# Two stacked graph attention layers: the next head's first three weight tiles made between the elus, kept in memory, and the softmax sum in column tiles

### What is the reference?

```python
def _gat_layer(x, src, dst, W, a_src, a_dst, b, heads, d_out, concat):
    h = (x @ W).reshape(N, heads, d_out)
    as_n = jnp.einsum('nhd,hd->nh', h, a_src)
    ad_n = jnp.einsum('nhd,hd->nh', h, a_dst)
    e = jax.nn.leaky_relu(as_n[src] + ad_n[dst], 0.2)
    e_max = jax.lax.stop_gradient(jax.ops.segment_max(e, dst, num_segments=N))
    ex = jnp.exp(e - e_max[dst])
    denom = jax.ops.segment_sum(ex, dst, num_segments=N)
    alpha = ex / (denom[dst] + 1e-16)
    out = jax.ops.segment_sum(alpha[:, :, None] * h[src], dst, num_segments=N)
    ...
# block 0: heads=8, d_out=96 then heads=1, d_out=768;  block 1: heads=4, d_out=512 then heads=1, d_out=768
x = _layernorm(x + layer2(elu(layer1(x))))      # twice, once for each block
```

### What was edited?

There are five parts.

- z by column tiles: in the second block the ones are 32 columns wide, and the four column parts of z (375, 375, 250 and 250 wide) go to four groups of 32 output partitions of one bank; z is turned by 3 products and not by 10 transposes, and ScalarE brings z out in 2 instructions and not in 3.
- The weights of tiles 0 to 2 of head k+1 are begun after the elu of chunk 1 of head k, around and after the elu of chunk 2. Their halves are made in one buffer (`kept_halves`), stored to memory (`kept`, 625 KB each) on SyncE's queue, and loaded by GpSimd's queue into their place once the last chunk has read it. For heads 1 and 2 these three loads stand in GpSimd's queue ahead of the load of x tile 2 for the next features.
- The remaining tiles go through three slots in place.
- The scaling jobs of the last weight matrix (`late_io`) run one place earlier.
- In the first block ScalarE takes exponentials 0, 1 and 2 of a head between the three copies of z and not behind them.

The diff, cut to what matters (`a_free` is moved and not changed):

```diff
...
     PIECES = [(0, 500), (500, 375), (875, 375)]
+    Z_PARTS = [(0, 375), (375, 375), (750, 250), (1000, 250)]
+    Z_COL = {c // P + i: 4 * i + j for j, (c, w) in enumerate(Z_PARTS) for i in range(w // P)}
     HALVES = [(0, FH + 1), (FH + 1, FH)]
...
     w2b_s = nc.dram_tensor("w2b_s", (128, KB, 2, F), F16, kind="Internal").ap()
+    N_KEPT = 3
+    kept = nc.dram_tensor("kept", (HB, N_KEPT, P, 2, N), F16, kind="Internal").ap()
     x1 = nc.dram_tensor("x1", (N, F), F32, kind="Internal").ap()
...
+        kept_halves = ring[:, 3, :].bitcast(F16).rearrange("p (l n) -> p l n", l=2)
         s_fill = sem("s_fill")
+        kept_stored = sem("kept_stored")
+        kept_in = [sem(f"kept_in{i}") for i in range(N_KEPT)]
         s_const = sem("s_const")
...
         LATE = [range(N_A + 2 * i, N_A + 2 * i + 2) for i in range(KB)]
-        LATE_AT = [LATE[i + 2] if i + 2 < KB else range(0) for i in range(KB)]
+        LATE_AT = [LATE[i + 3] if i + 3 < KB else range(0) for i in range(KB)]
         BESIDE_W = 5
...
         def stored_y(n):
...
             return [16 * len(range(i, n % T, 4)) + 16 * (n // T) * len(range(i, T, 4)) for i in range(4)]
+        def z_rows_in(n):
+            return 3 * min(n, HA) + 2 * max(n - HA, 0)
+        def a_free(eng, g, t):
...
         def pieces():
...
+            def load_kept(k):
+                for t in range(N_KEPT):
+                    a_free(pool, G1 + k, t)
+                    pool.wait_ge(kept_stored, 16 * ((k - 1) * N_KEPT + t + 1))
+                    pool.dma_start(ahl[0:P, :, t, :], kept[k, t]).then_inc(kept_in[t], 16)
             def arows(n, view, a_s, a_d, used):
...
                     n = k * T + i
+                    if k >= 2 and i == 2:
+                        load_kept(k - 1)
                     if n < 4:
...
             pool.wait_ge(lin_done, D2 + HB * T)
+            load_kept(HB - 1)
             pool.wait_ge(chunk_done, CC * (HB - 1))
...
                     sp.wait_ge(sub_done, subs(g))
-                    added(sp, 1)
+                    added(sp, min(g, HA))
                 sp.dma_start(p_b[:, :, :], p_rows[g].partition_broadcast(128)).then_inc(pb_in, 16)
...
             def store_h1(n, scratch, width, chunk):
...
                              hl_out[0:width, 1, :].rearrange("p (t n) -> p t n", n=P)).then_inc(h1_stored, 16)
+            def store_kept(k, t):
+                sp.wait_ge(lo_done, HL[G1 + k] * T + t + 1)
+                sp.dma_start(kept[k, t], kept_halves[0:P]).then_inc(kept_stored, 16)
...
             def store_turned(d):
...
             store_rows(G1 + 2, 2, 2)
+            late_io(LATE[2])
             for k in range(HB):
...
                     store_h1(n + c, h1s_1, 128, k * CC + c)
+                    if k + 1 < HB:
+                        for t in range(1) if c < CC - 2 else range(1, N_KEPT):
+                            store_kept(k + 1, t)
                     late_io(LATE_AT[k * CC + c])
...
             def z_step(n, t):
                 if t == 1:
-                    turn_z(n, CA)
+                    turn_z(n)
                 if 4 <= t < 7:
...
-            def turn_z(n, row):
-                pe.wait_ge(zi_done, 3 * (n + 1))
+            def turn_z(n):
+                pe.wait_ge(zi_done, z_rows_in(n + 1))
                 if n < HA:
...
                     pe.wait_ge(mt_used, rows(n + 1))
-                for t in range(T):
-                    last = nc.tensor.transpose(PS[0:P, 7, 2 * P + t:2 * P + t + 1], zb[row:row + 1, t * P:(t + 1) * P],
-                                               ident[row:row + 1, row:row + 1])
+                if n < HA:
+                    for t in range(T):
+                        last = nc.tensor.transpose(PS[0:P, 7, 2 * P + t:2 * P + t + 1], zb[CA:CA + 1, t * P:(t + 1) * P],
+                                                   ident[CA:CA + 1, CA:CA + 1])
+                else:
+                    for i in range(3):
+                        parts = len([w for _, w in Z_PARTS if w > i * P])
+                        last = nc.tensor.matmul(PS[0:P, 7, 2 * P + 4 * i:2 * P + 4 * i + parts],
+                                                zb[0:32 * parts, i * P:(i + 1) * P],
+                                                ident[0:32 * parts, 0:32 * parts:32], start=True, stop=True)
                 last.then_inc(zt_done, 1)
...
             def spread_z(n, q):
...
                 for t in range(c // P, (c + w) // P):
-                    last = nc.tensor.matmul(PS[:, 6, t * P - c:(t + 1) * P - c], rz[0:P, t:t + 1].to_broadcast([P, 128]),
+                    u = t if n < HA else Z_COL[t]
+                    last = nc.tensor.matmul(PS[:, 6, t * P - c:(t + 1) * P - c], rz[0:P, u:u + 1].to_broadcast([P, 128]),
                                             ident[0:P, 0:P], start=True, stop=True)
...
                 if 1 <= g < HA - 1:
-                    turn_z(g - 1, CA)
+                    turn_z(g - 1)
                     for q in range(3):
...
                     if (p - 2) % 5 == 0:
-                        pe.wait_ge(zi_done, 3 * (HA + (p - 2) // 5 + 1))
+                        pe.wait_ge(zi_done, z_rows_in(HA + (p - 2) // 5 + 1))
                     else:
...
                     pe.wait_ge(lo_done, HL[G1 + k] * T + t + 1)
-                    terms = [(ones[0:P, :], 0), (ones[0:P, :], 1)]
-                else:
-                    hs = [hh[0:P, k % 2, l, t, c1 * 128:(c1 + 1) * 128] for l in range(2)]
-                    terms = [(hs[0], 0), (hs[0], 1), (hs[1], 0)]
+                    if k >= 1 and t < N_KEPT:
+                        pe.wait_ge(kept_in[t], 16 * k)
+                    for l in range(2):
+                        for j, (c, w) in enumerate(Z_PARTS):
+                            last = nc.tensor.matmul(PS[32 * j:32 * j + 32, bank, 0:w], ones[0:P, 0:32],
+                                                    ahl[0:P, l, t, c:c + w], start=t == 0 and l == 0,
+                                                    stop=t == T - 1 and l == 1)
+                    if t == T - 1:
+                        last.then_inc(z_done, 1)
+                    return
+                hs = [hh[0:P, k % 2, l, t, c1 * 128:(c1 + 1) * 128] for l in range(2)]
+                terms = [(hs[0], 0), (hs[0], 1), (hs[1], 0)]
                 for i, (lhs, l) in enumerate(terms):
...
                 if t == T - 1:
-                    last.then_inc(z_done if c1 < 0 else chunk_done, 1)
+                    last.then_inc(chunk_done, 1)
...
                         if (c1 == 1 and t == 2) if joint else (c1 == 0 and t == 7):
-                            turn_z(HA + k, 0)
+                            turn_z(HA + k)
                         if c1 == 1 and (5 <= t < 8 if joint else 1 <= t < 4):
...
-        def a_free(eng, g, t):
...
+        def slot_of(t):
+            return 2 if t < N_KEPT else t % 3
...
         def elu_in(n, at):
...
                     sums_out(slice(CA, CA + 1), 3 * ((g - 1) % 2))
-                    z_out(g - 1, CA, range(3))
                 for t in range(3):
                     exp(t)
+                    if g >= 1:
+                        z_out(g - 1, CA, [t])
                 m_out(g + 1)
...
                     scores_out(2, 2, 2)
-                if i in (3, 7):
+                if i in (3, 7, 11):
                     split_jobs(LATE[i // 4])
...
+            def exp_next(g, t):
+                x_ = ring[0:P, slot_of(t), :]
+                act.wait_ge(sub_done, subs(g) + t + 1)
+                nc.scalar.activation(x_, x_, ACT.Exp, bias=al_low[0:P, g % 2, t:t + 1]).then_inc(exp_done, 1)
+            def high_next(g, t):
+                act.wait_ge(mul_done, g * T + t + 1)
+                if t >= N_KEPT:
+                    a_free(act, g, t)
+                    to = ahl[0:P, 0, t, :]
+                else:
+                    if t or g > G1 + 1:
+                        act.wait_ge(kept_stored, 16 * ((g - G1 - 1) * N_KEPT + t))
+                    to = kept_halves[0:P, 0, :]
+                nc.scalar.activation(to, ring[0:P, slot_of(t), :], ACT.Copy).then_inc(hi_done, 1)
             for k in range(HB):
...
                 act.wait_ge(z_done, k + 1)
-                sums_out(slice(0, 1), 3 * (5 * k % 2))
+                for parts, c, w in ((128, 0, 250), (64, 250, 125)):
+                    nc.scalar.activation(zb[0:parts, c:c + w], PS[0:parts, 3 * (5 * k % 2), c:c + w], ACT.Identity,
+                                         bias=eps_c[0:parts, 1:2]).then_inc(zi_done, 1)
                 z_out(HA + k, 128, range(3))
...
                     m_out(G1 + k + 1)
-                for c in range(1, CC - 1):
-                    elu(n + c)
+                elu(n + 1)
+                if k + 1 == HB:
+                    elu(n + 2)
+                    continue
+                g = G1 + k + 1
+                exp_next(g, 0)
+                high_next(g, 0)
+                elu_exp(n + 2, 128, n + 2, 0)
```

(91 more changed lines are left out.)

### Where does the old version spend its time?

How to read it: one execution, slowest core, us unless ns; L and a number is a source line. 1 busy time by engine, 2 the same in 40 slices (tenths; PEclk the granted TensorE clock), 3 DMA queues, 4 the chain that set the end, 5 groups by cost and what they waited for, 6 DMA issues and landing times.

```text
span 1715.2 us, 21115 instructions
## 1 busy us (share of the span) xinstructions
PE 1454.4 (85%) x7670; PEld 1003.1 (58%) x7670; DVE 1166.6 (68%) x1764; ACT 623.2 (36%) x776; POOL 123.5 (7%) x199
## 2 busy tenths in 40 slices
PE   6889864777766889789899989999997899998897
PEld 3567653444433458668767545555553457886686
DVE  7788968889888847897447465865867531115884
ACT  3245334566656631151114224534534430000510
POOL 6000001111101100000001000000000010000010
PEclk9999986878778889899999999999998999999899
DMA  3145305677767835204333219268245374110032
GB/s 99 48 117 196 113 32 84 150 158 156 154 144 142 184 104 158 80 17 128 94 108 95 76 70 129 81 109 118 88 68 79 71 116 173 45 61 22 1 118 72
DMA packets 104222, 174.06 MB, mean 101 GB/s; under 512 B 55057, under 2 KB 72265, under 8 KB 101640
## 3 DMA queue, kind: packets, MB, share of 16 engines
q1 hardware_dynamic: 86952, 86.33, 22.5%
q0 software_dynamic: 17184, 86.55, 20.6%
HBM read 130.60 MB, written 38.50 MB: 99 GB/s over the span
## 4 chain that ended last, share of the span: by engine, by line
PE 53%; DVE 19%; DMA 12%; ACT 9%; issue 6%; DVEq 1%; POOL 0%; ACTq 0%; POOLq 0%; SPq 0%
PE PS L768 15%; PE PS L970 9%; PE PS L771 8%; PE PS L1049 7%; DMA pool_buf<-p_rows 5%; DVE ring L1601 5%; DMA h1s<-hl_out 4%; PE PS L809 4%; PE PS L900 3%; DVE ring L1661 2%; PE PS L847 2%; DVE ring L1651 2%; ACT pool_buf L1324 2%; ACT pool_buf L1312 2%; PE PS L876 1%
## 5 line engine op out<-in xcount | busy, mean ns | idle before, releaser
L1049 PE MATMUL PS<-areg,hreg 125*128 125x375 f16 (+1 forms) x1440 | 266.9, 343 | 10.2 <-DVE pool_buf L1688 8.5
L876 PE MATMUL PS<-areg,hreg 125*128 125x375 f32 (+1 forms) x480 | 199.6, 573 | 51.2 <-DVE areg L1736 51.2
L970 PE MATMUL PS<-hreg,areg 125*125 125x385 f16 (+1 forms) x1200 | 209.0, 335 | 14.2 <-ACT areg L1223 13.0
L1049 PEld LDWEIGHTS PS<-areg,hreg 125*128 125x128 f16 x1440 | 141.3, 99 | 127.7 <-DVE pool_buf L1688 8.9
L970 PEld LDWEIGHTS PS<-hreg,areg 125*125 125x125 f16 x1200 | 166.2, 140 | 55.6 <-issue 13.3
L876 PEld LDWEIGHTS PS<-areg,hreg 125*128 125x128 f32 x480 | 97.8, 211 | 146.7 <-issue 72.5
L1789 DVE CUSTOM_DVE_ANT_0 pool_buf<-PS,pool_buf 125x768 bf16<-125x768 f32 x40 | 36.7, 956 | 135.6 <-ACT hreg L1376 115.1
L809 PE MATMUL PS<-areg 128*125 x528 | 109.9, 352 | 17.3 <-issue 9.8
L768 PE MATMUL PS<-pool_buf 128*125 128x512 f16 x360 | 116.7, 394 | 9.1 <-DVE hreg L1864 7.7
L1216 ACT ACTIVATE ring<-ring,al_low 125x1250 f32<-125x1250 f32 x60 | 80.2, 1337 | 105.1 <-DVE ring L1651 104.8
L1525 DVE TENSOR_SCALAR areg<-areg,p_b 128x1250 f16 x176 | 96.0, 589 | 25.9 <-PE PS L809 16.7
(11 more groups left out here) (201 smaller groups left out, 2313.8 us busy)
## 6 DMA issues: line engine op xcount, KB each, us to landing
pool_buf<-p_rows POOLq DMA_DIRECT2D x39, 610.4 KB, 9.4
pool_buf<-x1t POOLq DMA_DIRECT2D x38, 375.0 KB, 3.3
p_b<-p_rows SPq DMA_DIRECT2D x10, 1250.0 KB, 10.7
hreg<-in_L_gnn_W SPq DMA_DIRECT2D x48, 256.0 KB, 4.9
h1s<-hl_out SPq DMA_DIRECT2D x28, 312.5 KB, 7.9
ring<-h1s POOLq DMA_DIRECT2D x10, 875.0 KB, 4.7
pool_buf<-in_L_gnn_W SPq DMA_DIRECT2D x32, 192.0 KB, 7.0
w2b_s<-pool_buf SPq DMA_DIRECT2D x32, 192.0 KB, 7.5
```

The lines of the kernel that those rows point to most:

```text
L876: last = nc.tensor.matmul(PS[:, bank + q, 0:w], h0[0:P, t, g, :], a32[0:P, t, c:c + w], start=t == 0, stop=t == T - 1)
L970: last = nc.tensor.matmul(PS[0:P, b + i, 0:w], ahl[0:P, la, t, d * P:(d + 1) * P], hl2[0:P, lh, t, c:c + w], start=begin and la + lh == 0, ...
L1049: last = nc.tensor.matmul(PS[:, bank + q, 0:w], lhs, ahl[0:P, l, t, c:c + w], start=t == 0 and i == 0, stop=t == T - 1 and i == len(terms) ...
```

### How fast was the old version?

| | before |
|---|---|
| median of 3 runs (lowest to highest) | 1711.6 us (1710.37 to 1712.03) |
| the profiled execution: its time, its span | 1717.04 us, 1715.2 us |
| busy share of TensorE, VectorE, ScalarE | 85%, 68%, 36% |
| granted TensorE clock, mean | 0.92 |
| median from issue to landing: p_b<-p_rows (1250 KB) | 10.7 us |
| the same: h1s<-hl_out (312.5 KB, one half of an elu) | 7.9 us |
| the same: pool_buf<-x1t (375 KB, one tile of x for the features) | 3.3 us |

### What was expected?

ScalarE and accumulating transfers bound the first block; TensorE, with VectorE close behind, the second while features are computed. Terms -13 -7 -3 +20 = -3 us gave 1708 us, range 1685 to 1730.

### Faster or slower?

New time over old: 1.011, so slower.

The changed kernel took 1729.8 us (median of 4 runs, 1727.7 to 1732.0) against 1711.0 before: ratio 1.011, 95% interval 1.0091 to 1.0128. It is slower by 19 us. The profiled execution has a span of 1730.0 us; before it was 1715.2. Its first part is the gain that was meant, its second part a larger loss, as the table shows.

A forecast was written before the change was run, and what follows sets the result against it.

The forecast's parts named there:

- the three passages between heads: Second block, between heads: the trip of kept tiles idles TensorE, which then runs faster; +8, +7 and +5 us, together +20.
- The first block: Exponentials moved between copies of z fill ScalarE's waits; VectorE's work comes next, so 2.2 of 3.8 us in six heads: -13 us.
- Column tiles: Second block, z: about 0.35 us a tile if the four column groups overlap, saving 0.7 each, -7 us in the first head.
- the shorter turning of z: Second block: turning z takes 1.18 us for ten products, three should take 0.4; -3 us in four heads.
- the delay of the x tile: First passage: the x tile TensorE needs next queues behind the third kept load and lands about 15 us later.
- what TensorE was to win back by cheaper z: After idling in a passage, TensorE runs 0.7 us a tile faster over nine tiles, 6 us.
- being free of VectorE's limit: After idling in a passage, TensorE is no longer held by VectorE; no separate size stated.
- slower case: Contention with the elus' stores adds another 5 us to each passage: about 1723 us; chance of slower 0.36.

### Why was the prediction wrong?

The prediction was 1708 us, 3 us faster, with 1685 to 1730 as its range; the kernel took 1729.8, 19 us slower. The step that failed is the price of the three passages between heads: the prediction had the mechanism right and gave them +20 us together, and they took 44 us more.

**The main cause of the outcome is the trip of the early weight tiles through memory.** With the trip the kernel took 1722.4 us, and with the same early tiles written straight into their place 1668.9, both with the same short wait of SyncE (the last point but one below): 53.5 us for the trip alone. The trip was made in each of the three passages between heads. Three tiles shared one buffer, so a tile could be rounded only when the one before it had been stored. By the chain of waits the stores took 8.7, 13.2 and 6.8 us in series in the first passage and 8.7, 12.6 and 6.8 in the second. GpSimd's queue waited for the third of them, and behind it stood the load of the x tile that TensorE needed for the next features: in the first passage TensorE stood still for 24.1 us there, after 7.2 spent waiting for the first kept tile; in the second for 23.9 and 1.9. With the three loads put one by one behind later x tiles the kernel took 12 us less. And the trip had hardly any use: with the tiles written directly, ScalarE rounded the first of them 0.03 us after VectorE's product in the first two passages, with no wait for the place, and waited 0.9 us in the third.

Point by point:

- **The first block: foreseen in kind, too small in size.** The prediction gave 2.2 us a head in six heads, 13 us, for the three exponentials moved between the copies of z, the row of softmax sums. Alone this part measured 25 us (1708.4 to 1682.9). The period of a head fell from 43.6 to 39.1 us. The prediction argued that VectorE's own work comes next and so cut 3.8 us to 2.2; but VectorE was busy for 39.0 of the 43.6 us, so 4.5 us were to be had before it became the limit, and the change got nearly all of them. In the changed kernel the longer wait of SyncE took about 6 us back.
- **Column tiles: right in all, too large by the tile.** The prediction priced a tile of z at 0.35 us, 0.7 less than before, which is 7 us in the first head, and 10 us in all with the shorter turning of z; measured were 0.53 us less a tile (6.56 to 6.03 us) and 12.5 us in all (1682.9 to 1670.5). By the period, z costs 0.54 us a tile where it cost 1.07, half. The Trainium skill, "TensorE: Matmul & The Clock Gate", section "Why this matters for your kernels", gives 2.38 times for three tiles of 32 outputs and 512 columns, put in different groups of 32 output partitions; here it is 2.0 times with four, two of them 250 columns wide. The trace agrees in kind.
- **The passages: the step that failed.** The prediction saw the mechanism: one buffer, three stores in series, the x tile queued behind the third, TensorE idle. It gave +8, +7 and +5 us; against the kernel before the three passages took 22.1, 19.8 and 2.2 us more, and against the kernel with only the column tiles and the first block's part, 23.6, 23.7 and 6.4. Two terms of the first two passages were mis-sized. The first is the delay of the x tile. The prediction put it at 15 us; counted from the scaling of the head's first chunk, TensorE began the features of x tile 2 25.7 us later in the first passage (1074.03 - 997.74 against 1075.02 - 1024.43) and 22.7 in the second (1218.23 - 1141.25 against 1198.99 - 1144.69). The second store is the slowest of the chain; the elu's own stores and the load of the first kept tile run beside it, but how much of its 13 us is theirs was not tested. The second term is what TensorE was to win back by cheaper z, 6 us, and by being free of VectorE's limit, 1 or 2 more by the sum. By the end of the passage 3.6 and 4.0 us had come back. TensorE did run at 4.46 us a tile after the idle stretch (z at 1079.95, 1084.41 and 1088.86), where it had taken 4.96, but it then had to wait for VectorE, which kept its period of 5.29 us (its "sub" at 1087.60, 1092.89 and 1098.18), the same as in the kernel before. The kernels without a trip say the same: there the column tiles shorten the first two passages by 0.5 and 0.8 us. The prediction's slower case, 5 us more a passage from contention with the elu's stores, points the right way and is too small as well.
- **Not in the prediction: the longer wait.** One argument in the diff, that of SyncE's wait for the first block's accumulating transfers, held back the load of p_b, the broadcast row from which VectorE makes the weights: it was issued 10.9 to 11.8 us after the third transfer of a head and not 5.8, in five heads. Put back alone the wait was worth about 6 us, in the changed kernel (1722.4 us) and again in the kernel with the tiles written straight into place (1676.6 to 1668.9).
- **Not in the prediction: whether early weights are worth anything at all.** They are not here. In place and with the short wait they took 1668.9 us against 1670.5 with none. They need p_b, which lands 4 us after the elu of chunk 2 could start, and one tile is made first, so this elu starts 11 us later; it ends 4.4 us late, and that uses up what the early operations save.

That 1708 us was missed by only 22 us is in part luck: the passages were priced 24 us too low, and the first block, even after the wait took its 6 us, gave 6 us more than predicted.

The sum by single parts is -25 for the first block, -12.5 for the column tiles, -1.6 for the early weights in place, +53.5 for the trip and about +6 for the wait, +20 us; measured were +19. These are steps of one chain of kernels from before to after, so the sum must come out; it says only that kernels timed at different times agree to about 1 us.

### What carries over to other kernels?

Before data is parked in memory until its place is free, look up in the trace when the place becomes free: here the place was free when the first tile was ready in two passages of three and 0.9 us later in the third, and the parking alone cost 53.5 us. A chain of stores through one buffer cost the sum of their landing times under the traffic of that very stretch (28.7 us for three in the first passage), and a load that stood behind its end in an engine's queue took on all of it. What an engine wins after a delay is limited by the next engine's period (5.29 us here), so a gain by cheaper products is not to be set against the delay without that look. The size of a gain on a path is read from the busy time of the engine that comes next (39.0 of 43.6 us), and every changed wait in a diff is priced, also one that looks like bookkeeping.

### What did the runs show of the hardware?

In the changed kernel a store of 610 KB from an f16 buffer on 125 partitions took 6.8 us where the DMA engines were busy for 0.25 of the time, and 8.7 to 13.2 us where it was about 0.6, with the loads and stores of a weight matrix, the elu's stores and the load of a kept tile in flight. The load back had a median of 5.5 us from issue to landing, and the slowest took 10.9. TensorE idled for 7 us, made eight products at 1049 us and idled for 24 more. From 1042 to 1049 us the mean granted clock was 0.87; from 1049 to 1074 us it was 0.50, the level of 1.2 GHz, and it stayed there until about 1078; from 1078 to 1113 us it was 1.00, the level of 2.4 GHz. The features of the tile behind the idle stretch took 5.9 us and those of the next 4.0 (1074.03 to 1079.95, 1080.38 to 1084.41). So by an estimate from these two the lower clock cost about 2 us beyond the idle time itself.
